# A three-layer cross network on one core: layer 0's last chunk split like the others, PE's passes reordered, and the start rearranged

## What was changed

Layer 0's last chunk becomes a split unit with a place of its own in the product tile (SINGLE, k = 3): the plain weights and the plain product of layer 0 go, ACT rounds one more product of 512 columns a tile, POOL subtracts it, and PE makes three fp32r passes in place of one in fp32. The ring of two layer 0 buffers then counts N0 = 4 units a tile, not S0 = 3, and SPREAD has new numbers. PE makes, for each split unit, all passes that read the high part first (waiting on the rounding alone), then those that read the low part. At the start the ids of block 1 are loaded before the first block's rows are saved, 31 gathers of block 1 (14 before) precede POOL's layer 0 of tile 1, then 4 (12) and 4 (13) follow, and some loads change places.

```diff
-    UNITS0 = [(S, 0, 2), (S, 2, 2), (S, 4, 2), (L, 6, 1)]
+    UNITS0 = [(S, 0, 2), (S, 2, 2), (S, 4, 2), (S, 6, 1)]
-    SPREAD = (2, 3, 4, 6, 7, 11, 11)
+    SPREAD = (2, 3, 4, 5, 7, 8, 10)
...
-        N0, S0 = len(UNITS0), sum(split for split, *_ in UNITS0)
+        N0, SINGLE = len(UNITS0), len(UNITS0) - 1
         def buf0(t, k):
-            return (S0 * t + k) % RING0
+            return (N0 * t + k) % RING0
         def used0(g, k):
-            return N0 * g + k - 1 if k >= RING0 else N0 * (g - 1) + S0 + k - 1
+            return N0 * g + k + 1 - RING0
...
+            load_ids(1)
             save_rows(0)
-            load_ids(1)
             sp.wait_ge(xT_saved, XT_SAVES * 16)
             load_x3(0, 0)
             for k in (0, 3, 1, 2):
                 load_unit0(0, 0, k)
             load_early(0, 0)
+            load_x3(0, 1)
+            refill_units0(0, 0, 0, (0,))
             load_late(0, 0)
-            load_x3(0, 1)
-            refill_units0(0, 0, 0, (0, 3, 1, 2))
+            refill_units0(0, 0, 0, (1, 2, 3))
...
                 subtract_high(0)
-                pool.wait_ge(lo0_ready, S0 * g + 1)
-                multiply(sprod0, 1, sprod0_ready)
+                pool.wait_ge(lo0_ready, N0 * g + 1)
+                multiply(1)
                 if before_low:
                     before_low()
                 subtract_high(1)
-                pool.wait_ge(l0_used, N0 * g)
-                multiply(prod0, 3, prod0_ready)
-                pool.wait_ge(lo0_ready, S0 * g + 2)
-                multiply(sprod0, 2, sprod0_ready)
+                pool.wait_ge(lo0_ready, N0 * g + 2)
+                multiply(2)
+                multiply(SINGLE)
                 if between:
                     between()
                 subtract_high(2)
+                subtract_high(SINGLE)
...
-            BLOCK1 = (14, 26)
+            BLOCK1 = (31, 35)
...
             def round0(g, t, k):
-                act.wait_ge(sprod0_ready, S0 * g + k + 1)
+                n = UNITS0[k][2]
+                act.wait_ge(product0_sem(k), product0_count(g, k))
                 if not isinstance(g, int) or used0(g, k) > 0:
                     act.wait_ge(l0_used, used0(g, k))
-                nc.scalar.activation(p0_hi[0:R0, buf0(t, k), :, :], sprod0[0:R0, :, :], ACT.Copy).then_inc(hi0_ready, 1)
+                nc.scalar.activation(p0_hi[0:R0, buf0(t, k), 0:n, :], product0(k), ACT.Copy).then_inc(hi0_ready, 1)
...
                     round_high(splits[2:])
+                if not (last and t + 2 >= TILES):
+                    round0(g + 2, t + 2, SINGLE)
                 if not (last and t + 3 >= TILES):
                     round0(g + 3, t + 3, 0)
                 splits = splits_of(g, t, 2, last)
                 round_high(splits)
...
-            def split_chunk(out, w_hi, w_lo, hi, lo, start, stop):
+            def high_passes(out, w_hi, w_lo, hi, start):
                 nc.tensor.matmul(out, w_hi, hi, start=start, stop=False)
-                nc.tensor.matmul(out, w_hi, lo, start=False, stop=False)
-                return nc.tensor.matmul(out, w_lo, hi, start=False, stop=stop)
+                nc.tensor.matmul(out, w_lo, hi, start=False, stop=False)
+            def low_pass(out, w_hi, lo, stop):
+                return nc.tensor.matmul(out, w_hi, lo, start=False, stop=stop)
...
                     if u.split:
+                        pe.wait_ge(hi_ready, u.number + 1)
+                        for j in range(u.chunks):
+                            ch = u.chunk + j
+                            high_passes(z[:, :], w_hi[n][:, ch, :], w_lo[n][:, ch, :], p_hi[:, u.buf, j, :],
+                                        begin and j == 0)
                         pe.wait_ge(lo_ready, u.number + 1 + S_RING)
+                        for j in range(u.chunks):
+                            last = low_pass(z[:, :], w_hi[n][:, u.chunk + j, :], p_lo[:, u.buf, j, :],
+                                            end and j == u.chunks - 1)
```

More of the change, by code:

```diff
@@ L105, in sem @@
             return ctx.enter_context(nc.semaphore(name))
-        w = [sb(f"w{n}", [P, CHUNKS[n] - SPLIT_CHUNKS[n], P]) for n in range(3)]
+        w = [None] + [sb(f"w{n}", [P, CHUNKS[n] - SPLIT_CHUNKS[n], P]) for n in (1, 2)]
         w_hi = [sb(f"w{n}_hi", [P, SPLIT_CHUNKS[n], P], fp32r) for n in range(3)]
@@ L120, in cin_tower @@
         xbc = sb("xbc", [P, 2, C1, COLS])
-        prod0 = sb("prod0", [P, 1, COLS])
-        sprod0 = sb("sprod0", [P, SPLIT_N, COLS])
+        sprod0 = sb("sprod0", [P, SPLIT_N + 1, COLS])
         p0_hi = sb("p0_hi", [P, 2, SPLIT_N, COLS], fp32r)
@@ L187, in cin_tower @@
         lo0_ready = sem("lo0_ready")
-        prod0_ready = sem("prod0_ready")
+        single0_ready = sem("single0_ready")
         l0_used = sem("l0_used")
@@ L220, in cin_tower @@
         W_SAVES = 2 * 2 * len(range(0, W_WRAP, FIELDS))
-        W0_LOADS = 3 * U0 + 1
+        W0_LOADS = 2 * U0 + 1
         W_LOADS = 2 * sum(len([*pieces(0, SPLIT_CHUNKS[n]), *pieces(SPLIT_CHUNKS[n], C1)]) for n in (1, 2))
-        N0, S0 = len(UNITS0), sum(split for split, *_ in UNITS0)
+        N0, SINGLE = len(UNITS0), len(UNITS0) - 1
         LAST = BLOCKS * TILES - 1
@@ L227, in buf0, with product0, product0_sem, product0_count @@
         def buf0(t, k):
-            return (S0 * t + k) % RING0
-        assert S0 * TILES % RING0 == 0
+            return (N0 * t + k) % RING0
+        assert N0 * TILES % RING0 == 0
         def used0(g, k):
-            return N0 * g + k - 1 if k >= RING0 else N0 * (g - 1) + S0 + k - 1
+            return N0 * g + k + 1 - RING0
+        def product0(k):
+            return sprod0[0:R0, SPLIT_N:SPLIT_N + 1, :] if k == SINGLE else sprod0[0:R0, 0:SPLIT_N, :]
+        def product0_sem(k):
+            return single0_ready if k == SINGLE else sprod0_ready
+        def product0_count(g, k):
+            return g + 1 if k == SINGLE else SINGLE * g + k + 1
         def done(split, g, *pieces):
@@ L301, in refill_units0 @@
                 for k in units:
[L302 to L305, removed]
+                    sp.wait_ge(product0_sem(k), product0_count(g, k))
                     load_unit0(i + (t + 1) // TILES, (t + 1) % TILES, k)
@@ L344, in _ @@
                         sp.dma_start(dst, src[a * HALF:(a + 1) * HALF, 0:len(rows), :]).then_inc(w_rolled, 16)
-            sp.wait_ge(w0_zero, 3)
-            n = SPLIT_CHUNKS[0]
+            sp.wait_ge(w0_zero, 2)
             for u in range(U0):
                 to, of = slice(u * U0_ROWS, u * U0_ROWS + FIELDS), slice(u * FIELDS, (u + 1) * FIELDS)
-                sp.dma_start(staged[0][to, :, :], w_cin0[0][of, 0:n, :]).then_inc(w0_in, 16)
-                sp.dma_start(w[0][to, :, :], w_cin0[0][of, n:C0, :]).then_inc(w0_in, 16)
+                sp.dma_start(staged[0][to, :, :], w_cin0[0][of, :, :]).then_inc(w0_in, 16)
                 sp.dma_start(w0_swapped[to, :, :], w_cin0[1][of, :, :]).then_inc(w0_in, 16)
@@ L378, in _ @@
             load_late(0, 1)
-            refill_units0(1, 0, 1, (3, 2))
+            refill_units0(1, 0, 1, (2, 3))
             def step(i, t, fetch, last):
@@ L397, in step @@
                 if not (last and t + 3 >= TILES):
-                    refill_units0(g + 2, i, t + 2, (3, 2))
+                    refill_units0(g + 2, i, t + 2, (2, 3))
                 if not (last and t + 2 >= TILES):
@@ L476, in layer0, with multiply @@
                 g = i * TILES + t
-                def multiply(out, k, ready):
+                def multiply(k):
                     _, c, n = UNITS0[k]
                     pool.wait_ge(unit0_in[k], (g + 1) * 16)
-                    nc.gpsimd.tensor_tensor(out[0:R0, 0:n, :],
-                                            x3[0:R0, t % 2, :].unsqueeze(1).to_broadcast([R0, n, COLS]),
-                                            xroll[0:R0, c:c + n, :], ALU.mult).then_inc(ready, 1)
+                    nc.gpsimd.tensor_tensor(product0(k), x3[0:R0, t % 2, :].unsqueeze(1).to_broadcast([R0, n, COLS]),
+                                            xroll[0:R0, c:c + n, :], ALU.mult).then_inc(product0_sem(k), 1)
                 def subtract_high(k):
+                    n = UNITS0[k][2]
                     pool.wait_ge(l0_used, used0(g, k))
-                    pool.wait_ge(hi0_ready, S0 * g + k + 1)
-                    nc.gpsimd.tensor_tensor(p0_lo[0:R0, buf0(t, k), :, :], sprod0[0:R0, :, :],
-                                            p0_hi[0:R0, buf0(t, k), :, :], ALU.subtract).then_inc(lo0_ready, 1)
+                    pool.wait_ge(hi0_ready, N0 * g + k + 1)
+                    nc.gpsimd.tensor_tensor(p0_lo[0:R0, buf0(t, k), 0:n, :], product0(k),
+                                            p0_hi[0:R0, buf0(t, k), 0:n, :], ALU.subtract).then_inc(lo0_ready, 1)
                 pool.wait_ge(x3_in[t % 2], (i * (TILES // 2) + t // 2 + 1) * X3_LOADS * 16)
-                pool.wait_ge(lo0_ready, S0 * g)
-                multiply(sprod0, 0, sprod0_ready)
```

(64 more changed lines are left out.)

## The computation

```python
e = jnp.stack([tbl_f[ids[:, f]] for f in range(39)], axis=1)      # (2048, 39, 16), 39 tables
x0 = xk = e
for idx, (W, b) in enumerate(layers):                             # W: (39, fields of xk, 128)
    z = relu(einsum('bhd,bkd,hks->bsd', x0, xk, W) + b[None, :, None])
    if idx != 2:
        xk = z[:, :64, :]
        direct.append(z[:, 64:, :])
    else:
        direct.append(z)
h = concatenate([sum(concatenate(direct, 1), -1), dense_ctx], 1)  # (2048, 272)
y = relu(relu(h @ W_top1 + b_top1) @ W_top2 + b_top2) @ W_top3    # 512, 256, 1
```

## The kernel as it stood

| | before |
|---|---|
| median of 3 runs | 2600.47 us |
| the profiled execution | 2603.77 us, span 2602.0 us |
| busy, share of the span | PE 2462.4 us (95%), DVE 2210.3 (85%), POOL 1747.1 (67%), ACT 1099.5 (42%) |
| 520 to 1108 us (588 us) | PE 587.20 us busy, DVE 547.95, POOL 439.24, ACT 268.28 |
| 60 to 100 us (40 us) | PE 11.40 us busy |
| 100 to 340 us (240 us) | PE 196.33 us busy, in six windows |
| the steady stretch | a block of four tiles repeats every 147.2 us (519.98, 667.25, 814.49 in the chain that ended last) |

### Profiler output for the unedited kernel

One profiled execution on the slowest core, in us unless ns is written; L12 is line 12 of the kernel. 1 busy time (PEld: TensorE's weight loads), 2 busy tenths in 40 slices (PEclk: granted clock), 3 DMA queues, 4 the chain that ended last, 5 costly groups with the idle time before them and its releaser, 6 DMA issues.

```text
span 2602.0 us, 27653 instructions
## 1 busy us (share of the span) xinstructions
PE 2462.4 (95%) x7872; PEld 1478.6 (57%) x7872; DVE 2210.3 (85%) x1873; ACT 1099.5 (42%) x1284; POOL 1747.1 (67%) x1262
## 2 busy tenths in 40 slices
PE   0568899999999999999999999999999999999999
PEld 0335466666666666666666666666666665666643
DVE  1467799999999999999999989999999999999950
ACT  0233344444444444444444444444444444444422
POOL 5467678677867778676767867676767877645210
PEclk9889899999999999999999999999999999999999
DMA  7847477778866687877766887777667887667310
GB/s 207 240 132 220 133 234 207 213 191 223 229 206 199 199 239 193 211 207 236 202 212 201 208 228 201 214 203 242 202 189 212 214 218 214 215 206 219 122 49 0
DMA packets 302381, 513.26 MB, mean 197 GB/s; under 512 B 31481, under 2 KB 67182, under 8 KB 302348
## 3 DMA queue, kind: packets, MB, share of 16 engines
q1 hardware_dynamic: 281420, 505.77, 66.4%
q0 software_dynamic: 20928, 7.12, 2.8%
HBM read 489.05 MB, written 32.06 MB: 200 GB/s over the span
## 4 chain that ended last, share of the span: by engine, by line
PE 79%; POOL 10%; issue 4%; DMA 2%; DVE 2%; SPq 1%; ACT 1%; ACTq 0%; POOLq 0%; DVEq 0%
PE z L858 39%; PE z L825 12%; PE z L827 11%; PE z L826 11%; POOL emb L448 6%; POOL sprod L481 2%; PE z L881 2%; POOL p_lo L488 2%; DMA xroll<-x_transposed 1%; DVE p_lo L741 1%; PE z L955 1%; ACT p_hi L606 1%; SPq L313 1%; PE tp L819 1%; PE z L943 0%
## 5 line engine op out<-in xcount | busy, mean ns | idle before, releaser
L858 PE MATMUL z<-prod,w 128*128 128x512 f32 x2816 | 1307.6, 594 | 0.0
L606 ACT ACTIVATE p_hi<-sprod 128x1024 fp32r<-128x1024 f32 x576 | 588.3, 1021 | 865.7 <-DVE sprod L734 857.6
L825 PE MATMUL z<-p_hi,w_hi 128*128 128x512 f32 (+1 forms) x1536 | 854.8, 556 | 79.1 <-DVE p_lo L741 41.4
L734 DVE TENSOR_TENSOR prod<-z,xbc 128x1024 f32<-128x1024 f32 x704 | 849.8, 1215 | 0.0
L741 DVE TENSOR_TENSOR p_lo<-sprod,p_hi 128x1024 fp32r<-128x1024 f32 x576 | 705.6, 1225 | 140.7 <-ACT p_hi L606 136.4
L858 PEld LDWEIGHTS z<-prod,w 128*128 128x128 f32 x2816 | 535.2, 190 | 451.2 <-issue 401.1
L734 DVE TENSOR_TENSOR sprod<-z,xbc 128x1024 f32<-128x1024 f32 x576 | 709.9, 1233 | 90.3 <-ACT z L573 59.7
L488 POOL TENSOR_TENSOR p_lo<-sprod,p_hi 120x1024 fp32r<-120x1024 f32 x189 | 450.0, 2381 | 440.1 <-ACT p_hi L589 439.3
L448 POOL DMA_INDIRECT emb<-tbl,idx x624 | 594.9, 953 | 204.5 <-issue 174.8
L827 PE MATMUL z<-p_hi,w_lo 128*128 128x512 f32 (+1 forms) x1536 | 610.4, 397 | 0.0
L826 PE MATMUL z<-p_lo,w_hi 128*128 128x512 f32 (+1 forms) x1536 | 609.0, 396 | 0.0
(11 more groups left out here) (52 smaller groups left out, 326.9 us busy)
## 6 DMA issues: line engine op xcount, KB each, us to landing
xbc<-x_transposed SPq DMA_DIRECT2D x192, 768.0 KB, 10.8
xroll<-x_transposed SPq DMA_DIRECT2D x192, 512.0 KB, 10.8
xbc<-x_transposed SPq DMA_DIRECT2D x192, 512.0 KB, 10.4
xbc<-x_transposed SPq DMA_DIRECT2D x64, 1024.0 KB, 8.1
x_transposed<-xT SPq DMA_DIRECT2D x64, 312.0 KB
xroll<-x_transposed SPq DMA_DIRECT2D x64, 256.0 KB, 12.9
xbc<-x_transposed SPq DMA_DIRECT2D x64, 256.0 KB, 11.8
x<-x_transposed SPq DMA_DIRECT2D x192, 80.0 KB
```

What stands on the lines that cost most here:

```text
L606: nc.scalar.activation(p_hi[:, u.buf, :, :], sprod[:, :, :], ACT.Copy).then_inc(hi_ready, 1)
L734: nc.vector.tensor_tensor(out[:, 0:n, :], xk[:, :].unsqueeze(1).to_broadcast([P, n, COLS]), xbc[:, b, c:c + n, :], ALU.mult).then_inc(read ...
L825: nc.tensor.matmul(out, w_hi, hi, start=start, stop=False)
L858: last = nc.tensor.matmul(z[:, :], w[n][:, ch - SPLIT_CHUNKS[n], :], prod[:, u.buf, j, :], start=start, stop=stop)
```

## Forecast, written ahead of the run

The prediction took PE to bound the steady stretch. 2600 us, plus 168 for tile losses (58 x (2.4 + 0.5)), less 20 at the start, gave 2748, rounded to 2745 us, range 2680 to 2800; slower 0.85.

## On the chip

Change in run time: +11.0%.

The changed kernel takes 2887.67 us (2884.53 to 2889.65, 6 runs) against 2600.93 us: ratio 1.1101, 95% interval 1.1087 to 1.1115. It is 287 us slower; 2745 us was forecast, in a range to 2800 us. The profiled execution took 2888.55 us, with a span of 2886.8 us.

A forecast was written before the change was run, and what follows sets the result against it.

The forecast's parts named there:

- PE is the bound, and the ring and the spread make a stall each tile: Steady stretch: PE's matmuls stand back to back; ACT's wait for unit 2's buffer costs PE about 2.5 us each tile.
- DVE delayed by 4 us: At layer 2's second part, DVE, with about 1 us of lead, is delayed 4 us, giving 39.2 us a tile.
- much the same period, 39.2 us against 36.8: Steady tiles: DVE's delay gives about the period that PE's loss gives, 39.2 us a tile against 36.8.
- 58 tiles: Number of tiles charged with the loss: 58 x (2.4 + 0.5) = 168 us.
- 0.5 us for tiles with 12 gathers: POOL's product for unit 2 comes later there and holds ACT again; 0.5 us a tile added.
- 0.16 us a tile saved by splitting the last chunk: Layer 0's last chunk on PE: three passes take 0.70 us instead of 0.86, saving 0.16 us a tile.
- the start, forecast to gain 20 us: Kernel start: seventeen gathers, some 21 us, fit POOL's 21.80 us idle gap; 20 us counted as gain.
- saves nothing: PE's passes in the steady stretch: taking the rounded parts first gains nothing, as PE hardly waits for low parts.
- The other side, 2571 us,: DVE's lead hides ACT's wait, PE stays full, saving 9 us plus 20 at the start: 2571 us; faster given 0.13.

## Looking back

### Why the prediction had the direction and half the size

**The cause.** The changed kernel is 287 us slower because ACT, which works its list in order, reaches the rounding of the next tile's unit 0 just ahead of the rounding that PE needs for layer 2's second part, and that unit 0 now comes late in two ways. Its buffer is the one that unit 2 of the tile before holds, and PE finishes unit 2 only behind plain unit 8, the last of layer 1's part (ACT waits up to 6.2 us). And POOL can make its product only after it has subtracted the single product (of layer 0's last chunk, the new split unit), which ACT rounds just before (4.0 us of waiting seen once the first wait is gone). For layer 2's rounding PE then stands 2.06 us in three of the four tiles of a block and 3.44 us in the other, and behind most of these stalls it runs at the lower clock. With both mends, SPREAD = (2, 3, 4, 5, 6, 6, 11) for the first and the single product rounded one split unit earlier for the second, the kernel took 2597.14 us (the mended kernel below): ACT's wait for PE was gone, its wait for POOL's product had shrunk from 4.0 to about 1 us (from 7.5 to 4.5 in a block's tile with three gathers in between), and in the steady stretch (1000 to 2200 us) PE no longer waited for the rounding. With the first mend alone it took 2776.77 us, with the second alone 2832.46. The first also puts the last chunk behind plain unit 11; put there alone, in one run, it was worth 19 us.

**Right: PE is the bound, and the ring and the spread make a stall each tile.** The prediction reckoned that ACT would wait for unit 2 and PE lose about 2.5 us a tile. In the steady stretch PE waited 67.4 us for ACT's rounding in about 28.8 tiles, 2.3 us each. The closeness is in part luck: where the foreseen wait ended last PE stood 2.06 us, and the 3.44 us of every fourth tile came from another wait (below), which the prediction did not see. One sum in it was off: it had DVE delayed by 4 us, while its own times for the subtraction, 1016.5 before and 1021.4 after, give 4.9.

**The step that failed: "much the same period, 39.2 us against 36.8".** The prediction let the time for a tile grow by PE's stall alone. From the first to the last reading of layer 2's accumulator 63 tiles take 41.6 us each, against 36.9 before. The forecast period left out two terms (and was counted over 58 tiles, not 63):
- The clock. Around these stalls PE ran at a granted clock of 0.50 for 3.4, 3.4, 0 and 6.8 us in the four tiles of a block, which is 3.4 us a tile at half speed or 1.7 us lost; its busy time for a tile rose by 1.8 us, from 36.7 to 38.5, with slightly less work in it. The prediction took a stall to cost only its own length. The Trainium skill, "TensorE: Matmul & The Clock Gate", section "HAM oscillation — how this bites in real kernels", describes a kernel that waits for data in every round of its loop and starts each next round at the lower clock. The trace agrees in three tiles of four (0.50 with stalls of 3.44 and 2.06 us) and not in the fourth, where the clock stayed at 1.00 behind 2.06 us.
- What had stood behind plain unit 11, the tile's last, where PE next needs layer 2's accumulator. The old spread put two layer 0 chunks there, 0.70 and 0.86 us of PE work, while ACT read the accumulator in 0.69 us; the new one puts none, and PE waits 0.7 us a tile (20.9 us in 28.8 tiles). The prediction looked at which unit frees the ring, and not at what the moved chunks had covered.

Together: 2.3 + 0.7 + 1.8 is 4.8 us a tile, near the 4.7 us between 41.6 and 36.9. Over 63 tiles 4.7 us are 296 us; less 11 us by which the first tile came earlier, 285, near the measured 287.

**Missed, though hidden by the first: the round trip.** The prediction never followed the single product from ACT to POOL and back to ACT. In 48 tiles of the changed kernel ACT's wait for PE ended last, up to 6.2 us after it began; in one tile of four, where three gathers stand between POOL's subtraction and its product, the round trip itself did, after 7.5 us. So naming the one wait came near the length of the stall, but not to how to mend it: 176 of 287 us stayed with that wait removed.

**Wrong: 0.5 us for tiles with 12 gathers.** It was added for a product of POOL that would come late and hold ACT again. In tiles with 12 gathers ACT did wait for that product, but less than before: 0.77 and 1.73 us (at 1222 and 1265 us) against 3.33 and 2.49 us in the kernel before (at 968 and 941 us). PE had no wait behind it: in the steady stretch it waited only for layer 2's first product and for the reading of the accumulator. So the term, 29 us of the forecast, brought it nearer to the measured time by luck.

**Not seen: 0.16 us a tile saved by splitting the last chunk.** The prediction gave PE this gain in each tile, 9 us in all if it stayed full. In the mended kernel a tile takes 37.0 us against 36.9 before, though PE waits only 0.1 us in it. The mended kernel with the old start took 2618.95 us, 15 more than the kernel before beside it: 5.6 us ahead of the first reading of layer 2's accumulator and 9.5 in the 63 tiles that follow. So the forecast gain of 9 us did not show in the time; what took it is open, and no run changed the split alone.

**Right in size in the mended kernel: the start, forecast to gain 20 us.** Putting the old start back there cost 22 us; no run parted the moved gathers from the moved loads. In the changed kernel itself the first reading of layer 2's accumulator came only 10.8 us earlier than before.

**Half right: the order of passes "saves nothing".** Put back in the mended kernel, the old order costs 14 us, 13 of them in the period (37.23 against 37.03 us). With the old order the mended kernel's PE waited 9.0 us for low parts in 1200 us, eight times, about once a block; with the new one it did not. In the kernel before that wait was 1.5 us in the same stretch, so there was next to nothing to save there, as the prediction said; in the mended one there was.

**The other side, 2571 us,** was the way to a faster kernel: DVE far enough ahead to hide ACT's wait, and PE full. Before the change DVE had the low part ready at 1017.7 us for PE's passes at 1019.1, a lead of 1.4 us; in the changed kernel it stood 7.1 us a tile for ACT (205.3 us in 28.8 tiles), and PE's stall stayed.

### What to carry to other kernels

When a buffer ring or an issue list changes its period, follow every in-order engine to its next instruction: list the wait ahead of it, who ends that wait, and what stands behind it for the engine that sets the pace. Look for a second wait beside the first before reckoning what a mend will give; removing one of two gave 111 and 55 us here, both 291. A stall of the matmul engine is priced with the slow clock that can follow it, and work is not moved from a place before asking what it covered there.

### What the runs showed that was not expected

Of three equal stalls of 2.06 us in a block, two were followed by 3.4 us at a granted clock of 0.50 and one by none; the stall of 3.44 us came with 6.8 us. The stall of 0.85 us that ended at 1251.1 us was followed by a stretch at 1.00 (1251 to 1254 us). But filling the short stall did not give its length back: with the last chunk moved behind plain unit 11, and nothing else, PE's waits for the reading of the accumulator fell by 40 us over the span (46.4 to 6.2), and the time by 19, at a mean clock of 0.951 in place of 0.959. With unit 2 finished early in both kernels, the same move took those waits from 46.4 to 6.5 us and the time from 2780.72 to 2776.77 us, at a mean clock of 0.969 in place of 0.985. The kernels with 2780.72 us and with the lone move are single runs, and why the clock was lower with the shorter waits is open.
